# GpSimd forms two sums of a gated scan, and a centring, a square and a direct term change place

### Which function is being tuned?

```python
xn = _ln(xs, ln1_g, ln1_b)                       # xs: x and its three flips
xi, z = jnp.split(xn @ in_w, 2, axis=-1)
xc = silu(depthwise_conv3x3(xi) + conv_b)
Bs, Cs = jnp.split(xc @ xproj_w, 2, axis=-1)
dt = softplus(Bs @ dt_w + dt_b)
y = dt * jnp.sum(Bs * Cs, axis=-1, keepdims=True) + xc * D
y = y * silu(z)
y = _ln(y, nrm_g, nrm_b) @ out_w                 # then the four directions are flipped back and averaged
x = agg + shortcut
x = gelu(_ln(x, ln2_g, ln2_b) @ w1 + b1) @ w2 + b2 + x
```

### Which lines change?

GpSimd takes the two additions of direct term and scan (directions 0 and 1) from VectorE. On TensorE the centring of direction 0 moves behind the states of the second pair. On ScalarE the square of direction 0 moves behind the load of the softplus table. On VectorE the direct term of direction 2 moves ahead of the second pair's state products.

```diff
@@ TensorE
             convolve_paired(3)
+            pe.wait_ge(xc_ready, 4)
+            states(1)
             pe.wait_ge(yg_ready, 1)
             centre(0, yb)
-            pe.wait_ge(xc_ready, 4)
-            states(1)
             pe.wait_ge(u_ready, 2)
             step(1)
             pe.wait_ge(sqL_ready, 1)
@@ ScalarE
             convolved(3)
+            table(SOFTPLUS)
             square(0, KINDS)
-            table(SOFTPLUS)
             step_size(2)
             step_size(3)
@@ VectorE, scanned(d)
                 v.tensor_tensor(dt[:, d], slot(SUM_SLOTS[0][d]), dt[:, d], ALU.mult).then_inc(u_ready, 1)
-                dve.wait_ge(u_ready, d + 1)
-                v.tensor_tensor(yb[:, d], yb[:, d], dt[:, d], ALU.add).then_inc(yg_ready, 1)
@@ VectorE
             for d in range(2):
                 scanned(d)
+            direct(2)
             state_products(1)
-            direct(2)
             direct(3)
@@ GpSimd
             g.tensor_scalar(w1g[:], part("w1"), part("ln2_g"), None, ALU.mult).then_inc(w1g_ready, 1)
+            for d in range(2):
+                pool.wait_ge(u_ready, d + 1)
+                pool.wait_ge(g_ready, d + 1)
+                g.tensor_tensor(yb[:, d], yb[:, d], dt[:, d], ALU.add).then_inc(yg_ready, 1)
```

### Where does the old version spend its time?

How to read it: one execution, slowest core, us unless ns; L and a number is a source line. 1 busy time by engine, 2 the same in 40 slices (tenths; PEclk the granted TensorE clock), 3 DMA queues, 4 the chain that set the end, 5 groups by cost and what they waited for, 6 DMA issues and landing times.

```text
span 76.0 us, 1773 instructions; the slowest of 8 cores (74.1 to 76.0 us)
## 1 busy us (share of the span) xinstructions
PE 66.4 (87%) x746; PEld 40.4 (53%) x746; DVE 37.2 (49%) x100; ACT 44.9 (59%) x77; POOL 6.8 (9%) x16
## 2 busy tenths in 40 slices
PE   4997999999698967998999999999898899979640
PEld 4864589555296734754667256434333332668410
DVE  4500045926559340450996200660998995655130
ACT  6000699048695396447783743644979897346940
POOL 7100940750000000000000000000000000000000
PEclk9999999999999999999999999999999999999999
DMA  0979989100000000000000000000000000000002
GB/s 10 100 221 290 318 269 327 62 0 0 0 0 0 13 0 0 0 0 0 0 0 4 0 9 0 0 9 0 0 0 0 0 0 9 0 0 0 9 0 78
DMA packets 1256, 3.28 MB, mean 43 GB/s; under 512 B 272, under 2 KB 528, under 8 KB 1248
## 3 DMA queue, kind: packets, MB, share of 16 engines
q1 hardware_dynamic: 1248, 3.16, 15.0%
HBM read 3.02 MB, written 0.15 MB: 42 GB/s over the span
## 4 chain that ended last, share of the span: by engine, by line
PE 63%; ACT 16%; DVE 7%; DMA 7%; issue 3%; ACTq 1%; SPq 0%; DVEq 0%
PE ps L488 7%; DMA pack_x_sb<-pack_x 7%; PE ps L341 5%; PE ps L479 5%; PE ps L579 4%; PE ps L297 4%; PE ps L518 3%; PE ps L442 3%; PE ps L301 3%; PE ps L503 3%; ACT dt L732 3%; PE ps L497 2%; PE ps L395 2%; PE ps L326 2%; PE ps L469 2%
## 5 line engine op out<-in xcount | busy, mean ns | idle before, releaser
L297 PE MATMUL ps<-idle 128*128 128x128 f32 x50 | 8.2, 311 | 1.0 <-DVE idle L792 1.0
L297 PEld LDWEIGHTS ps<-idle 128*128 128x128 f32 x50 | 7.5, 219 | 1.5 <-DVE idle L792 1.0
L488 PE MATMUL ps<-x_tok,pack_d_sb 64*64 64x288 f32 x96 | 7.0, 412 | 0.1
L341 PE MATMUL ps<-xa,pack_q_sb 128*32 128x288 f32 x48 | 6.4, 406 | 0.0
L341 PE MATMUL ps<-xb,pack_q_sb 128*32 128x288 f32 x48 | 6.4, 407 | 0.0
L950 DVE SCALAR_TENSOR_TENSOR yb<-xc,pack_c_sb,zs 128x576 f32<-128x576 f32 x4 | 3.2, 813 | 5.9 <-ACT xc L724 5.9
L488 PEld LDWEIGHTS ps<-x_tok,pack_d_sb 64*64 64x64 f32 x96 | 3.2, 132 | 3.5 <-issue 2.2
L724 ACT ACTIVATE xc<-ps,pack_c_sb 128x576 f32<-128x576 f32 x4 | 3.0, 742 | 3.3 <-PE ps L488 3.3
L301 PE MATMUL ps<-sq,mean 128*128 128x288 f32 x12 | 3.8, 427 | 0.8 <-ACT sq L700 0.6
L649 ACT ACTIVATE sq<-ps 128x288 f32<-128x288 f32 x2 | 0.8, 412 | 5.8 <-PE ps L317 5.8
L732 ACT ACTIVATE dt<-ps,pack_c_sb 128x576 f32<-128x576 f32 x4 | 2.7, 738 | 2.5 <-PE ps L503 2.5
(11 more groups left out here) (194 smaller groups left out, 139.2 us busy)
## 6 DMA issues: line engine op xcount, KB each, us to landing
pack_r_sb<-pack_r SPq DMA_DIRECT2D x1, 966.5 KB, 9.3
pack_d_sb<-pack_d SPq DMA_DIRECT2D x1, 544.0 KB, 10.6
pack_q_sb<-pack_q SPq DMA_DIRECT2D x1, 408.0 KB, 6.5
pack_c_sb<-pack_c SPq DMA_DIRECT2D x1, 373.5 KB, 11.1
pack_b_sb<-pack_b SPq DMA_DIRECT2D x1, 330.0 KB, 5.9
pack_x_sb<-pack_x SPq DMA_DIRECT2D x1, 288.0 KB, 5.2
out<-fin SPq DMA_DIRECT2D x2, 72.0 KB, 1.6
pack_a_sb<-pack_a SPq DMA_DIRECT2D x1, 34.5 KB, 1.8
```

Source lines behind the costliest of these rows:

```text
L297: mm(ps[:, b, 0:P], idle[:], idle[:], start=True, stop=True)
L341: last = mm(bank(CONV_BANK[g], HALF, slice(C * t, C * (t + 1))), weights[:, k, a], (xb if a else xa)[:, HH * c + k:HH * (c + 1) + k, 0:G], ...
L488: last = mm(bank(2 * SLOT[d] + kind, HALF, part_rows(h)), w_conv[rows, k, block], window(d, k)[rows], start=(begins and k == 0), stop=(k = ...
```

### How long did it take before?

| what | before |
|---|---|
| time, median of 3 runs | 77.45 us (77.33 to 77.48) |
| profiled execution: its own time | 77.76 us |
| its span (slowest core; the cores span 74.1 to 76.0 us) | 76.0 us |
| TensorE matmul busy | 66.4 us (87%) |
| ScalarE busy | 44.9 us (59%) |
| VectorE busy | 37.2 us (49%) |
| GpSimd busy | 6.8 us (9%) |
| chain of waits that ended last, by engine | TensorE 63%, ScalarE 16%, VectorE 7%, DMA 7% |

### What was expected?

The prediction took the chain from the last convolution's SiLU through the second pair's states and step product to TensorE's last stretch as the bound. It added the delay, 77.45 + 0.4 = 77.85 us, between 77.4 and 78.25.

### Faster or slower?

Run time went up by 0.64%.

| what | after |
|---|---|
| time, median of 7 runs | 78.03 us (77.47 to 80.17); before, 7 runs: 77.36 us (77.23 to 77.48) |
| ratio to before, 95% interval | 1.0064 (1.0036 to 1.0091) |
| profiled execution: its own time | 78.03 us |
| its span (slowest core; the cores span 74.6 to 76.2 us) | 76.2 us |
| GpSimd busy | 10.0 us (13%) |

The kernel became slower by 0.64%, that is 0.50 us of 77.36 (0.28 to 0.70).

A forecast was written before the change was run, and what follows sets the result against it.

The forecast's parts named there:

- The sums on VectorE and the softplus table: VectorE's two sums and ScalarE's table load (ended 59.02 us, softplus began 59.26): off the critical chain, freeing only slack.
- the chain: Last convolution's SiLU, second pair's states, copy of B, second step product, direction 2's softplus, direction 1's square, TensorE's last stretch.
- The step product would start 0.35 to 0.5 us later: TensorE behind the second pair's states: the moved centring delays the step product from 58.44 to about 58.8 to 58.95.
- The moved square: ScalarE, 0.66 us: fits barely between the centring's end near 58.9 and the later softplus, may add a few hundredths.
- From the softplus on every piece hands the delay on: Softplus to the end: the delay passes on whole, TensorE being full up to the last variances.
- GpSimd should not matter: First sum on GpSimd, begun near 55.5: ready by about 57.0, over a microsecond before the centring asks; similar product 1.42 us.
- The way to the other side: Centring overlaps the states' end, freed VectorE delivers second pair's products earlier: about 77.3 us; faster by over 0.2% given 0.12.

### Why was the prediction right?

The main cause of the measured slowdown is the centring of direction 0 in its new place on TensorE. Ahead of the second pair's states it had run in a hole, while TensorE waited for the last convolution's SiLU. Behind the states it takes 0.65 us of TensorE's stream, of which only 0.26 had been free, and pushes the step product from 1.37 to 1.76 us after the states' start, and the softplus from 2.19 to 2.59. With only the centring and its square moved, and both sums left on VectorE, the kernel took 77.83 us against 77.40 (ratio 1.0045, 1.0018 to 1.0072) and showed the same 4.19 us, against 3.79, between the states and the square of direction 1. With the full change the ratio was 1.0064 (1.0036 to 1.0091).

Point by point:

- *The sums on VectorE and the softplus table were not on the chain, so freeing them gains nothing.* Right. VectorE's next work for the second pair, the copy of B, waited 0.31 us for the states after the change, where it had waited 0.16 us, and its product with the sums over states waited 0.96 us for TensorE. Moving the table alone gave a ratio of 1.0009 (0.9981 to 1.0038).
- *The step product would start 0.35 to 0.5 us later, the sum being 0.4 us.* The step product starts 0.39 us later and the chain behind it 0.40 us. The size came out partly by luck. The prediction let the centring take 0.56 us (a block of eight in a full stream) to 0.72 us (alone), from the recorded end of the states. The 0.56 was read from the step product, whose matmuls have another shape; the centring held TensorE 0.65 us (58.05 to 58.70). And the next block begins 0.07 us ahead of the recorded end of the states (1.11 us after their start, against a length of 1.18), so the hole was 0.26 us and not 0.19. These two misreadings work against each other at the lower end of the range. The trace of before had a row of the right shape, two blocks of the centring's matmuls behind each other, 0.63 us longer than one block of 0.72:

```profile
60.05 1.35 PE L518 MATMUL ps<-yb,pack_d_sb 64*64 64x288 f32 x16 [0.30 <-ACT dt L732]
```

- *The moved square would fit between centring and softplus barely, and might add a few hundredths.* It fitted, and added about 0.01 us: the step product ended at 59.47, the square at 59.51, and the softplus began at 59.53, 0.83 us after the step product's start, where it had been 0.82.
- *From the softplus on every piece hands the delay on.* Right: the last output operation begins 12.69 us after the square of direction 1 in both kernels.
- *GpSimd should not matter, with 1.42 us a sum.* Right for the full change, because its orders give the sum time: the first sum took 1.40 us, ended at 56.78, and was asked for at 58.05. The sentence does not hold beyond those orders, and the prediction did not say so. With the sums on GpSimd, and the centring and its square left in their old places, the kernel took 78.07 us (ratio 1.0091, 1.0065 to 1.0117): TensorE waited 0.75 us for the sum, and the states began 0.54 us later. So the moves are the price of having the sum on GpSimd: by the traces they replace a delay of 0.54 us with one of 0.40.
- *GpSimd's second sum and VectorE's direct term of direction 2* were left uncosted; they turned out slower than such operations alone, in slack (below).

The way to the other side, that the centring would overlap the end of the states and the freed VectorE would deliver earlier, did not come about: TensorE had 0.26 us free for 0.65, and VectorE's products waited for TensorE.

The measured ratio is somewhat above what the trace accounts for, 0.40 of 77.4 being 0.5%; its interval holds that value, and the traces show no second cost: the stretch from the first pair's sums over states to the second pair's states, and the one from the square of direction 1 to the last output, have the same length before and after, within 0.01 us on every core.

### What carries over to other kernels?

An operation that runs while its in-order engine waits for something else is free only in that place; moved behind the thing waited for, it costs its stream time less what is free there (here 0.65 us less 0.26). Before moving work to a slower idle engine, look at who asks first for its result and when: here the sum took 1.40 us on GpSimd against 0.76 on VectorE, and the centring that needs it stood in a hole just long enough for it, so the move cost either a wait or the hole. The centring behind the step product, a third place, was not run. When two blocks share a stream, take the cost of each from a row of its own shape, and count holes from start to start. Freeing an engine whose next operation already waits for another one yields only a longer wait.

### What did the runs show of the hardware?

GpSimd and VectorE slowed each other where they overlapped, though neither waited for the other's data there. The two sums and the direct terms by line, in the trace of the full change (durations in ns, minimum, median, maximum; starts in us):

```profile
L1039 POOL TENSOR_TENSOR yb<-yb,dt x2: 1403/1664/1924, 55.4 to 56.7; 128x576 f32<-128x576 f32 x2
```

```profile
L950 DVE SCALAR_TENSOR_TENSOR yb<-xc,pack_c_sb,zs x4: 807/819/1521, 47.3 to 58.6; 128x576 f32<-128x576 f32 x4
```

The direct term that began at 55.87, inside GpSimd's first sum, took 1.52 us; with only the centring and its square moved, where GpSimd is idle in this stage, all four direct terms took 809 to 819 ns:

```profile
L950 DVE SCALAR_TENSOR_TENSOR yb<-xc,pack_c_sb,zs x4: 809/815/819, 46.8 to 58.8; 128x576 f32<-128x576 f32 x4
```

GpSimd's second sum, begun at 56.73 inside that direct term, took 1.92 us where the first took 1.40. On every core the direct term and the second sum have these lengths within 0.01 us. In both cases the operation that began later was lengthened. The copy of B and the product with C, which read one operand from PSUM and ran during the second sum, kept their 0.46 us.

The Trainium skill, "SBUF — State Buffer", section "Who interferes with whom", says that a VectorE instruction with two SBUF inputs contends with a GpSimd instruction that reads SBUF, and that a VectorE instruction with at most one SBUF input, outside the two-port modes, does not contend. The traces agree: the direct term, with two SBUF operands, lost 0.71 us, and the PSUM readers lost nothing. The Trainium skill, "SBUF — State Buffer", section "SBUF: two separate sides", says further that whichever of the two starts first gets the shared ports for the whole instruction and the other fully blocks. The order agrees; the full length does not come out of the records. The first sum ran another 0.91 us from the direct term's start (55.87 to 56.78), and the direct term lost 0.71; the direct term ran another 0.66 us from the second sum's start (56.73 to 57.39), and that sum lost 0.52. No run here shows why less was lost, and none shows a cost of this in the time, since the direct term ended at 57.39, before the copy of B could begin at 57.70.

For the length of a GpSimd sum, the Trainium skill, "GPSIMD Engine Reference", section "Elementwise — side-by-side cycle accounting", gives about 2.6 cycles an element for such an addition, and its section "Specifications" a clock of 1.2 GHz. An estimate from these two figures of the Trainium skill is 576 x 2.6 / 1.2 ns = 1.25 us, without what it takes to start the instruction; the first sum took 1.40 us, and no run here shows what the other 0.15 us are.
